# Two-layer attention and expert kernel: where the first layer's expert stage issues the shared expert's loads, the expert weights and the row numbers

**Profile.** One profiled execution on the slowest core, in us unless ns is written; L12 is line 12 of the kernel. 1 busy time (PEld: TensorE's weight loads), 2 busy tenths in 40 slices (PEclk: granted clock), 3 DMA queues, 4 the chain that ended last, 5 costly groups with the idle time before them and its releaser, 6 DMA issues.

```text
span 1638.0 us, 46884 instructions
## 1 busy us (share of the span) xinstructions
PE 1523.8 (93%) x18055; PEld 1110.6 (68%) x18059; DVE 1025.1 (63%) x2095; ACT 1007.8 (62%) x2071; POOL 830.5 (51%) x908
## 2 busy tenths in 40 slices
PE   7999999999999999999999989899998999999884
PEld 5555444555545889988777756666666999996553
DVE  6788898878775222212499969877775222226997
ACT  5767666777765444544545557777776455456773
POOL 7334587888874455545212210377774555552432
PEclk9999999999999999999999989999999999999998
DMA  9910002000004889888344310011113544433434
GB/s 313 417 56 1 8 31 100 29 28 30 30 29 85 229 216 245 230 216 235 91 117 120 85 55 3 16 50 44 47 45 60 95 89 101 90 70 97 117 100 117
DMA packets 296954, 169.45 MB, mean 103 GB/s; under 512 B 198080, under 2 KB 273216, under 8 KB 293792
## 3 DMA queue, kind: packets, MB, share of 16 engines
q1 hardware_dynamic: 277312, 128.45, 30.1%
q0 software_dynamic: 16832, 34.64, 6.1%
q10 hardware_dynamic: 2592, 3.38, 0.7%
HBM read 96.74 MB, written 69.63 MB: 102 GB/s over the span
## 4 chain that ended last, share of the span: by engine, by line
PE 59%; DVE 12%; issue 9%; POOL 9%; DMA 4%; ACT 4%; SPq 3%; DVEq 0%; POOLq 0%; ACTq 0%
PE ps L1884 12%; PE ps L1875 12%; PE ps L1688 6%; POOL xd L624 4%; DVE s_RS L1355 4%; PE ps L1916 4%; POOL s_S L657 4%; PE ps L1904 3%; PE ps L1779 3%; DMA s_W<-in_ew 3%; PE ps L1816 3%; ACT s_PX L883 3%; PE ps L1712 3%; PE ps L1652 2%; SPq L461 2%
## 5 line engine op out<-in xcount | busy, mean ns | idle before, releaser
L817 ACT ACTIVATE s_S<-ps 128x512 f32<-128x512 f32 x384 | 208.4, 595 | 141.4 <-PE ps L1688 141.4
L624 POOL DMA_INDIRECT xd<-s_XN,s_slots x256 | 251.2, 981 | 84.8 <-issue 62.2
L1542 DVE TENSOR_TENSOR s_PP<-ps,s_S 128x1024 f32<-128x1024 f32 x192 | 234.4, 1221 | 74.2 <-PE ps L1688 52.7
L1688 PE MATMUL ps<-s_QM,s_KK 32*128 32x512 f32 x1536 | 233.8, 639 | 2.7 <-ACT s_S L817 2.7
L906 ACT ACTIVATE s_HH<-ps,s_LG 128x256 f32<-128x256 f32 x284 | 125.2, 474 | 138.1 <-PE ps L1875 135.5
L641 POOL DMA_INDIRECT yd<-s_Y,s_to x142 | 136.0, 958 | 138.4 <-DVE s_Y L1484 114.3
L657 POOL TENSOR_SCALAR_AFFINE_SELECT s_S<-s_S 128x1024 f32<-128x1024 f32 x128 | 140.6, 1098 | 114.3 <-ACT s_S L817 113.7
L1355 DVE TENSOR_REDUCE s_RS<-ps 128x8 f32<-128x1024 f32 x128 | 150.3, 1216 | 62.0 <-PE ps L1783 62.0
L883 ACT ACTIVATE s_PX<-ps,s_scl 128x1024 f32<-128x1024 f32 x128 | 135.7, 1111 | 86.8 <-PE ps L1826 86.8
L906 ACT ACTIVATE s_XN<-ps,s_b1s 128x256 f32<-128x256 f32 x256 | 113.3, 474 | 113.9 <-PE ps L1875 110.6
L641 POOL DMA_INDIRECT yd<-s_XN,s_to x128 | 122.5, 957 | 117.0 <-DVE s_XN L1484 95.1
(11 more groups left out here) (223 smaller groups left out, 2782.8 us busy)
## 6 DMA issues: line engine op xcount, KB each, us to landing
s_W<-in_ew SPq DMA_DIRECT2D x71, 576.0 KB, 4.6
s_X<-xd SPq DMA_DIRECT2D x540, 32.0 KB
xd<-s_zero SPq DMA_DIRECT2D x16, 1056.0 KB, 18.1
s_YG<-yd SPq DMA_DIRECT2D x32, 256.0 KB, 3.7
s_XN<-yd SPq DMA_DIRECT2D x32, 256.0 KB, 4.0
yd<-s_zero SPq DMA_DIRECT2D x7, 1056.0 KB, 27.9
s_XN<-in_x SPq DMA_DIRECT2D x8, 512.0 KB, 7.1
xd<-s_XN,s_slots POOLq DMA_INDIRECT x256
```

Of the source, the lines that this page charges most:

```text
L624: e.indirect_dma_start(out=xd, out_offset=bass.IndirectOffsetOnAxis(ap=m.slots[:, k, i:i + 1], axis=0), in_=m.XNp[:, i, 0:C + 1], in_offse ...
L817: e.mul(m.S1[u % 3][:, t * 512:(t + 1) * 512], m.PA[:, t * 512:(t + 1) * 512], 1.0 / 64.0).then_inc(s.ev1, 1)
L1542: e.tensor_tensor(m.PP[u % 4][:], m.PB[u % 2], m.S1[u % 3][:], ALU.mult).then_inc(s.prod, 1)
L1688: return e.matmul(out, m.KK[k][32 * r:32 * r + 32, kind, kc * P:(kc + 1) * P], m.QM[k][32 * r:32 * r + 32, kind, :, qc * P:(qc + 1) * P], ...
```

**Old kernel.**

| what | value |
|---|---|
| median of 3 runs (lowest to highest) | 1639.22 us (1637.23 to 1644.84) |
| the profiled execution's own time, and its span | 1639.27 us, 1638.0 us |
| TensorE matmul busy / VectorE / ScalarE / GpSimd | 93% / 63% / 62% / 51% |
| window 520 to 790 us (expert tiles of layer one): bytes moved, mean rate | 59.29 MB, 220 GB/s |
| same window: weights, row loads, row-number loads issued | 66 x 576 KB, 268 x 32 KB, 8 |
| same window: for the stage behind | 5 x 256 KB (x), 2 x 256 KB, 2 x 64 KB, 2 KB (shared expert, projection) |
| up products waiting for row transposes in the whole kernel | 3.7 us |

**Task.**

```python
xf = x.reshape(-1, h)                                   # 8192 tokens, h = 128
top_scores, top_idx = jax.lax.top_k(_sigmoid(xf @ gate_w + bias), 2)
w = ...                                                 # the two scores, normalised, at their experts
hact = _gelu_exact(einsum('th,ehi->tei', xf, up_w) + up_b)      # e = 8 experts, i = 512
eo = einsum('tei,eih->teh', hact, down_w) + down_b
combined = einsum('teh,te->th', eo * 0.1, w)
shared = (_gelu_exact(xf @ sw_up + sb_up) @ sw_down + sb_down) * 0.1
out = shared + combined
```

**Change tried.** Three things are done. The row numbers of every group but the first are issued by ScalarE, after the activations of tile i (i mod 8 = 4), in both layers. In layer one, each step issues the next tile's weights in front of the row loads. The ten loads for the stage behind are a generator now, and one is issued per step from i = 30 on; SyncE's wait for all of attention (`s.yt`), which stood before them, is in the generator too, and two waits on attention's semaphores (`s.ka`, `s.qm`) stand in its old place.

```diff
+def row_numbers(e, m, s, x, n, w):
+    i, k, before = 8 * w, min(8 * w + 8, x.n), n * row_groups(m.x0) + w
+    if before:
+        e.wait_ge(s.to, before)
+    e.dma_start(m.at_row[n][:, 2 * i:2 * k], x.rows[i * SL:k * SL, C].rearrange("(i p) -> p i", p=P),
+                allow_slow_non_contiguous=True).then_inc(s.at_row, 16)
 def expert_rows(e, m, s, x, n):
...
+    later = first_stage_loads(e, m, s) if n == 0 else iter(())
     for i in range(4):
         load(i)
-    numbers(0)
+    row_numbers(e, m, s, x, n, 0)
     if n == 0:
-        first_stage_loads(e, m, s)
+        e.wait_ge(s.ka, 2 * NB)
+        e.wait_ge(s.qm, 2 * NB)
     load(4)
     for i in range(x.n):
+        if n == 0 and 1 <= i < x.n - 4:
+            expert_weights(e, m, s, i + 4)
         if i + 5 < x.n:
             load(i + 5)
-        if n == 0 and 1 <= i < x.n - 4:
-            expert_weights(e, m, s, i + 4)
-        if i % 8 == 4 and i // 8 + 1 < row_groups(x):
-            numbers(i // 8 + 1)
+        if 30 <= i < 50:
+            next(later, None)
+    for _ in later:
+        pass
...
 def first_stage_loads(e, m, s):
     a = m.a
     e.wait_ge(s.yt, NB)
-    e.dma_start(m.swu[:], a["sw_up"]).then_inc(s.sw, 16)
-    e.dma_start(m.swd[:], a["sw_down"].rearrange("(p j) n -> p j n", j=4)).then_inc(s.sw, 16)
-    e.dma_start(m.sbu[:], a["sb_up"].rearrange("(p j) -> p j", j=4)).then_inc(s.sw, 16)
-    e.dma_start(m.sbd[:], a["sb_down"].partition_broadcast(P)).then_inc(s.sw, 16)
-    e.dma_start(m.WO[:], a["wout"]).then_inc(s.sw, 16)
+    for d, src in ((m.swu[:], a["sw_up"]), (m.swd[:], a["sw_down"].rearrange("(p j) n -> p j n", j=4)),
+                   (m.sbu[:], a["sb_up"].rearrange("(p j) -> p j", j=4)), (m.sbd[:], a["sb_down"].partition_broadcast(P)),
+                   (m.WO[:], a["wout"])):
+        e.dma_start(d, src).then_inc(s.sw, 16)
+        yield
     for g in range(5):
         load_rows(e, m, s, g)
+        yield
...
 def expert_act(e, m, s, x, n, func, bias):
...
         if n == 1 and i % 8 == 4 and 16 <= i + 4 < x.n:
             second_weights(e, m, s, (i + 4) // 8)
+        if i % 8 == 4 and i // 8 + 1 < row_groups(x):
+            row_numbers(e, m, s, x, n, i // 8 + 1)
```

**Predicted.** TensorE was taken to set the pace in layer one's expert tiles as long as weights arrive. Of 17 us lost, 3 at the spread loads and 5 from number packets stay: 9 us gained, 1630.5 us, range 1622 to 1639.

**After the run.** Run time went down by 1.1%.

| kernel | median, us | lowest to highest | runs |
|---|---|---|---|
| before | 1639.68 | 1637.23 to 1644.84 | 4 |
| after | 1623.78 | 1622.38 to 1627.48 | 4 |

The ratio after to before is 0.9892, with a 95% interval from 0.9873 to 0.9910: 15.9 us or 1.1% faster, more than the 9 us forecast.

What follows compares the result with a forecast made beforehand.

Steps and rivals of the forecast that it cites:

- TensorE sets the pace at 3.51 us per tile, and 17 us of the stretch are lost to waiting for weights: Layer one's 71 expert tiles: TensorE paces at 3.51 us while weights arrive; some 17 of 264.4 us are lost.
- 11 us of it come from eight number loads, 6 us from ten early loads: Layer one's loss: 1.4 us at each of eight row-number loads, 11 us; other 6 us from ten early loads, 1.9 MB.
- 3 us are lost again where the ten loads are spread: In the 20 steps from tile 30, 1.9 MB more needs near 265 GB/s, so 3 us are lost again.
- The numbers' small packets keep 5 us from any queue: Row-number loads, though on another queue, take the same transfer engines and keep some 5 us of the loss.
- Layer two hardly moves: Layer two's time should hardly change, since its weights are loaded once per expert.
- The way to the slower side: Transfers limit layer one's middle tiles; spread loads cost 8 us, numbers still contend: about 1642 us; no separate chance given.

Runs made afterwards that it cites:

- more loads added: Kernel after with twenty extra 256 KB loads in steps 6 to 25 and two of four row loads per tile from 5 on issued by ScalarE: 1628.17 us.
- the kernel after with the numbers twice: Kernel after with each of layer one's row-number loads but the first issued twice, both copies by ScalarE, the second into an unread buffer: 1627.24 us.

**Why the prediction was wrong in size and right in direction.**

The main cause of the gain, 15.9 us, is that SyncE, which issues every load of the stage, was short of time for issuing. It needed 3.12 to 3.2 us per expert tile, of the 3.51 us that TensorE takes. A row-number load made that one step 6.6 us on average. Eight steps thus took at least 7 x 3.13 + 6.6 = 28.5 us, and TensorE's eight take 28.1 us, so SyncE never caught up, though it waited for nothing: its mean time from one tile's weights to the next was 3.76 us. Weights went out 5.4 us ahead of their up product on average, and a transfer took 4.4 to 5.3 us where TensorE waited for it. The transfers themselves were not slower behind a number load (last packet 3.8 us after the issue, 4.1 elsewhere). With the numbers on ScalarE, eight steps need 8 x 3.13 = 25 us. SyncE caught up, the mean lead became 8.0 us, and the up products' stretch fell from 264.4 to 247.3 us. Shown from the other side: when only two of the four row loads of each tile were issued by ScalarE, with none of the three edits made, the stretch was 247.5 us and the time 1622.0 us; and with two 512-byte loads more per step on SyncE the kernel after had a stretch of 294.8 us, 47.5 longer.

Why a number load holds the next issue on its engine stays open: by the engine's own work, or by a queue that takes no more.

The forecast was 9 us faster, in a range of 1622 to 1639 us; 1623.8 us was measured, inside the range but nearly twice the gain. The prediction's steps, one by one:

- *TensorE sets the pace at 3.51 us per tile, and 17 us of the stretch are lost to waiting for weights.* Right. 17.1 us is what came back.
- *11 us of it come from eight number loads, 6 us from ten early loads.* The first is too small and the second too large. Moving the number loads alone won 14.6 us of stretch; spreading the early loads alone made it 3.4 us longer, and putting them back early in the kernel after cost 0.6 us, which is within the noise. It was reckoned from the next weights going out 2.4 us late; on average a number load made the step 3.5 us longer (6.6 instead of 3.13), and none of it was made up. The early loads put SyncE about 5 us behind for once (ten issues of 0.36 to 0.51 us), but it was the number loads that kept it there.
- *3 us are lost again where the ten loads are spread, since the transfers would be near their limit.* This step failed. The reason given was a DMA share of 0.95 at 254 GB/s, with 265 GB/s asked for. The 265 came from spreading the 1.9 MB over 20 steps; the change issues one load per step, so they go out in ten (631.5 to 666.8 us), which by the same working asks for about 290. Even so the kernel after ran these steps without a pause of TensorE, at a share of up to 1.06 and 270 GB/s, and lost 0.7 us behind them; with more loads added the transfers carried 295 GB/s at 1.13. The spread loads did take lead, with issues of about 0.45 us each and steps of 3.9 us on SyncE: it fell from 9.1 to 5.1 us in those steps, and that was just enough. (The lead is the time from a tile's weight issue to its up product.)
- *The numbers' small packets keep 5 us from any queue.* This step failed too. With them on ScalarE's queue, weights were waited for 0.7 us in the whole stretch; issued twice there, they cost 1.8 us of stretch. What they cost was SyncE's time for issuing, not the transfers' time. The two failed terms, 8 us together, are the whole distance between the 9 us forecast and the 17 us of the stretch.
- *Layer two hardly moves.* Right: its up products' stretch was 224.3 us before and after. There are no weights per tile there.
- *The way to the slower side, transfers as the limit in the middle tiles,* did not occur, for the same reason as the 3 us.

The Trainium skill, in "DMA: Bandwidth & Descriptors", section "Issuing engines are not separate DMA queues", says that transfers started by ScalarE, SyncE or GpSimd all run on the same 16 transfer engines, and that issuing from several engines only saves the sequencer's time to initiate, "which is usually small relative to the DMA itself". The traces agree with what is saved, and not with its being small: here it was 16.9 us, with half the row loads moved and no byte less. The same page, in "Queues, rings and completion order", says that each transfer engine takes turns between the queues it has work for. By that rule a number load on a queue of its own can be passed by the weights. Nothing here rests on it: with half the rows moved, the number loads stayed in the weights' queue and no weights were waited for.

**What to carry to other kernels.**

Add up what the issuing engine does in one step of the loop: here 0.36 us for the weights, about 0.48 for each of four row loads, and 0.85 between them, against a step of 3.51 us. These 3.13 us are 0.89 of the step, and one number load in eight steps was enough to be never caught up; another engine with time to spare should then take a part. The sign in the trace is the distance between two issues of the same kind: shorter than TensorE's step, it shows an engine catching up, and one that never settles at the step is behind for good. Put a transfer of thousands of 4-byte elements on an engine that issues nothing else for a while: here that was ScalarE, and the eight of them cost no more than the 0.7 us for which weights were still waited for.

Do not take what a view names as the end of a wait for its cause before the program's own wait has been looked up. And do not judge a part of a change by running it alone where an engine is behind: spreading the ten loads lost 3.4 us alone and nothing in the whole.

**What the runs showed of the hardware that was not expected.**

- A load of 2048 elements of 4 bytes was itself issued in 0.37 to 0.45 us in most cases, on SyncE and ScalarE alike; it is the next issue on the same engine that is held. In the kernel before that was the first row issue behind it, and the four together took 4.1 to 6.6 us instead of 1.9. Whether the engine is held by its own work or by a queue that is full, no run shows. The timeline of ScalarE in the kernel after with the numbers twice shows it without any neighbour:

```profile
592.43 0.37 ACTq L458 DMA_DIRECT2D s_at_row<-xd  x1
592.83 1.98 ACTq L461 DMA_DIRECT2D s_twice<-xd  x1
...
620.54 0.38 ACTq L458 DMA_DIRECT2D s_at_row<-xd  x1
620.95 3.53 ACTq L461 DMA_DIRECT2D s_twice<-xd  x1
```

  The first copy takes 0.4 us, and the same load right behind it 2.0 and 3.5 us in these two. In the kernel after ScalarE issues nothing else for eight tiles, so the hold falls on nobody.
- A weight transfer issued behind a number load in the same queue moved its first packet 0.62 to 0.82 us after the end of its issue (48 transfers in six kernels); for the other weight transfers the middle value was 0.62 to 0.78 us. All of the delay was in the issue.
- The DMA share went to 1.13 over 65 us (295 GB/s) and 1.15 in single windows. A value near 1 in this column does not mean that no more fits.
